# Dilated local attention inside a four-layer kernel: k and q made by halves, k padded by ScalarE, the maximum in two steps, and the sum of exponentials moved ahead of the products with v

**Trace summary.** The page is one execution under the profiler, slowest core; times in us unless marked ns, Lnnn a source line. Parts: engine busy times, 40 slices in busy tenths (PEclk is TensorE's granted clock), DMA queues, the critical chain, the costliest instruction groups (busy, mean ns, idle before and its releaser), DMA issues.

```text
span 314.9 us, 8701 instructions
## 1 busy us (share of the span) xinstructions
PE 279.6 (89%) x3340; PEld 187.3 (59%) x3347; DVE 221.4 (70%) x440; ACT 145.2 (46%) x354; POOL 151.8 (48%) x255
## 2 busy tenths in 40 slices
PE   8798799999999999999999999979886776899982
PEld 3234557777777777777787777743333563446642
DVE  0826666767676776767767676773778699889995
ACT  2004666554564546654565545614130842178511
POOL 9400047778877787778877787730000166200000
PEclk9999999999999999999999999999999978999998
DMA  7000000000000000000000000000000000000001
GB/s 269 40 0 2 0 1 2 0 0 0 0 0 0 0 0 0 0 0 0 0 0 0 0 0 0 0 4 0 0 2 0 0 2 0 1 2 0 0 2 67
DMA packets 875, 3.11 MB, mean 10 GB/s; under 512 B 96, under 2 KB 96, under 8 KB 864
## 3 DMA queue, kind: packets, MB, share of 16 engines
q1 hardware_dynamic: 864, 2.96, 2.6%
HBM read 2.44 MB, written 0.52 MB: 9 GB/s over the span
## 4 chain that ended last, share of the span: by engine, by line
PE 68%; DVE 23%; ACT 4%; issue 4%; POOL 1%; DVEq 0%; POOLq 0%; ACTq 0%
PE ps L1128 16%; PE ps L1110 9%; PE ps L1119 9%; PE ps L1138 6%; DVE arena_mem L766 4%; PE ps L1315 3%; PE ps L1346 2%; PE ps L988 2%; DVE arena_att L850 2%; PE ps L1194 2%; PE ps L1013 2%; PE ps L1239 2%; DVE uf L870 2%; PE ps L1354 1%; ACT act_u L474 1%
## 5 line engine op out<-in xcount | busy, mean ns | idle before, releaser
L988 PE MATMUL ps<-zero 128*128 128x512 bf16 x133 | 35.0, 408 | 4.6 <-DVE uf L870 2.7
L342 POOL TENSOR_TENSOR arena_mem<-arena_mem,keep_e 128x512 f32<-128x512 f32 x32 | 34.3, 1073 | 0.0
L351 POOL TENSOR_TENSOR arena_mem<-arena_mem,keep_d 128x512 f32<-128x512 f32 x32 | 33.2, 1039 | 0.0
L759 DVE TENSOR_TENSOR arena_mem<-ps,arena_mem 128x512 f32<-128x512 f32 x49 | 32.0, 681 | 0.0
L484 ACT ACTIVATE arena_mem<-ps 128x512 f32<-128x512 f32 x48 | 28.7, 597 | 7.1 <-PE ps L1128 5.0
L1128 PE MATMUL ps<-const_sb,arena_mem 128*128 128x128 f32 x192 | 31.5, 287 | 0.0
L988 PEld LDWEIGHTS ps<-zero 128*128 128x128 bf16 x139 | 13.5, 104 | 23.8 <-issue 8.2
L474 ACT ACTIVATE act_u<-ps 128x128 f32<-128x128 f32 x32 | 8.9, 278 | 34.9 <-PE ps L1110 34.9
L1119 PE MATMUL ps<-act_u,arena_mem 128*64 128x16 f32 x512 | 20.6, 211 | 2.3
L1119 PEld LDWEIGHTS ps<-act_u,arena_mem 128*64 128x64 f32 x512 | 18.0, 137 | 7.7 <-issue 6.6
L777 DVE TENSOR_TENSOR ps<-ps,eta_d 128x512 f32<-128x512 f32 x32 | 22.1, 691 | 0.0
(11 more groups left out here) (269 smaller groups left out, 646.5 us busy)
## 6 DMA issues: line engine op xcount, KB each, us to landing
param_sb<-param SPq DMA_DIRECT2D x1, 840.5 KB, 8.2
arena_conv<-band SPq DMA_DIRECT2D x1, 576.0 KB, 6.5
xs_sb<-xs SPq DMA_DIRECT2D x1, 512.0 KB, 3.4
out<-xh SPq DMA_DIRECT2D x2, 256.0 KB, 2.1
const_sb<-const SPq DMA_DIRECT2D x1, 449.5 KB, 4.0
```

Of the source, the lines that this page charges most:

```text
L342: pool.tensor_tensor(qe[:, m, :].rearrange("p (b d) -> p b d", b=8), we[:, m, :].rearrange("p (b d) -> p b d", b=8), keep_e[:, bass.ts(t, ...
L351: pool.tensor_tensor(by_pair(kept), by_pair(w), keep_d[:, bass.ts(t, J)].unsqueeze(2).broadcast_to([P, J, E1]), ALU.mult).then_inc(sem("ke ...
L759: dve.tensor_tensor(by_pair(w11 if m == 1 else we[:, m, :]), momentum(m), by_pair(qe[:, m, :]), ALU.add)\
L988: pe.matmul(ps[:, bank, :], zero_bf[:, 0:P], zero_bf[:, :], start=True, stop=True)
```

**Timings so far.**

| what | us |
|---|---|
| median of 3 runs | 319.49 (319.34 to 323.37) |
| profiled execution, own time | 316.7 |
| its span | 314.9 |
| busy: PE 279.6, DVE 221.4, POOL 151.8, ACT 145.2 | |
| attention and the residual sum, from the first k matmul to `bn_stats` | 227.60 to 270.64 |

**Reference program.**

```python
x = x + L0_conv(gn(x)); x = x + L1_memory(gn(x))
x = x + L2_attention(gn(x), W_qkv)          # the layer that changes
x = x + L3_scan(gn(x))

def L2_attention(x, W_qkv):                 # x: 8 images, 16 x 16, 64 channels, 8 heads of 8
    q, k, v = split(x @ W_qkv.T)            # each [b, c, h, w]
    k, v = unfold(k), unfold(v)             # 9 neighbours at distance 0 or 3, zeros outside
    attn = einsum('bndm,bndkm->bnmk', q, k) * scale
    attn = softmax(attn, axis=-1)           # over the 9 neighbours
    return einsum('bnmk,bndkm->bnmd', attn, v)
```

**Modification.** TensorE makes k and q half by half (k0, q0, k1, q1), each half with its own signal; v follows as before. ScalarE pads each half of k, ahead of v. VectorE no longer copies k: the first three products are made in two halves each (the first halves of all three, then the second halves), the other six whole. The maximum is taken over maps 0 to 7, then joined with map 8. The sum of exponentials and its reciprocal stand ahead of the first product with v. VectorE makes both halves of `x3`, GpSimd none, and `group_norm(2)` goes through its pieces in order. TensorE's second run of `keep_warm` waits for both halves of `x3`.

```diff
 POOL  pool.wait_ge(sem("pv_ready"), NK + 1)
-      pool.tensor_tensor(columns_first(x3[:, acc_half(0)]), bhw(acc[:, acc_half(0)], 2), bhw(xc[:, acc_half(0)], 2), ALU.add).then_inc(sem("x3_ready"), 1)
 ACT
-            act.wait_ge(sem("aqkv_done"), 3)
+            for n in range(2):
+                act.wait_ge(sem("ak_done"), n + 1)
+                act.activation(kpad[:, 2 * n:2 * n + 2, 3:3 + H, 3:3 + W], bhw(ps[:, 2 + n, :], 2), ACT.Copy).then_inc(sem("ak_ready"), 1)
+            act.wait_ge(sem("av_done"), 1)
             act.activation(vpad[:, :, 3:3 + H, 3:3 + W], bhw(psf[:, 4 * BANK:6 * BANK], J), ACT.Copy).then_inc(sem("av_ready"), 1)
 DVE
-            dve.wait_ge(sem("aqkv_done"), 1)
-            dve.tensor_copy(kpad[:, :, 3:3 + H, 3:3 + W], bhw(psf[:, 2 * BANK:4 * BANK], J)).then_inc(sem("ak_ready"), 1)
-            for n in range(NK):
+            def times_k(n, first, end):
+                cols = slice(first * HW, end * HW)
+                return dve.tensor_tensor(bhw(prod[n % 4][:, cols], end - first), bhw(psf[:, cols], end - first),
+                                         shifted(kpad[:, first:end], n), ALU.mult)
+            dve.wait_ge(sem("aq_done"), 1)
             dve.wait_ge(sem("ak_ready"), 1)
+            for n in range(3):
+                times_k(n, 0, 2)
+            dve.wait_ge(sem("aq_done"), 2)
+            dve.wait_ge(sem("ak_ready"), 2)
+            for n in range(3):
+                times_k(n, 2, J).then_inc(sem("qk_dve"), 1)
+            for n in range(3, NK):
 ...
+            dve.wait_ge(sem("qk_sum"), NK - 1)
+            link(dve.tensor_reduce(mx[:, :], scores[:, 0:NK - 1].rearrange("p k n -> p n k"), AX_X, ALU.max))
             dve.wait_ge(sem("qk_sum"), NK)
-            link(dve.tensor_reduce(mx[:, :], scores.rearrange("p k n -> p n k"), AX_X, ALU.max))
+            link(dve.tensor_tensor(mx[:, :], mx[:, :], scores[:, NK - 1, :], ALU.max))
 ...
+            dve.wait_ge(sem("exp_done"), 2)
+            link(dve.tensor_reduce(rs[:, :], ex.rearrange("p (k n) -> p n k", k=NK), AX_X, ALU.add))
+            dve.reciprocal(rs[:, :], rs[:, :]).then_inc(sem("att_ready"), 1)
             for n in range(NK):
                 times_v(n)
-                if n == 1:
-                    (the same three lines stood here)
 ...
-            dve.wait_ge(sem("pv_ready"), NK + 2)
-            link(dve.tensor_tensor(columns_first(x3[:, acc_half(1)]), bhw(acc[:, acc_half(1)], 2), bhw(xc[:, acc_half(1)], 2), ALU.add))
+            for i in range(2):
+                dve.wait_ge(sem("pv_ready"), NK + 1 + i)
+                dve.tensor_tensor(columns_first(x3[:, acc_half(i)]), bhw(acc[:, acc_half(i)], 2), bhw(xc[:, acc_half(i)], 2), ALU.add).then_inc(sem("x3_ready"), 1)
+            dve.wait_ge(sem("x3_ready"), 2)
 PE
-            project(2, par("attn_k"), xn, 1).then_inc(sem("aqkv_done"), 1)
-            project(0, par("attn_q"), xn).then_inc(sem("aqkv_done"), 1)
-            project(4, par("attn_v"), xn).then_inc(sem("aqkv_done"), 1)
+            for n in range(2):
+                normalised(1, n)
+                pe.matmul(ps[:, 2 + n, :], par("attn_k"), xn[:, n * BANK:(n + 1) * BANK], start=True, stop=True).then_inc(sem("ak_done"), 1)
+                pe.matmul(ps[:, n, :], par("attn_q"), xn[:, n * BANK:(n + 1) * BANK], start=True, stop=True).then_inc(sem("aq_done"), 1)
+            project(4, par("attn_v"), xn).then_inc(sem("av_done"), 1)
 ...
-            pe.wait_ge(sem("x3_ready"), 1)
+            pe.wait_ge(sem("x3_ready"), 2)
             keep_warm(6, 8)
```

More of the change, by code:

```diff
@@ L675, in group_norm @@
             def group_norm(n):
-                for j in (2, 3, 0, 1) if n == 2 else range(J):
-                    if n == 2 and j == 0:
-                        dve.wait_ge(sem("x3_ready"), 1)
+                for j in range(J):
                     src = x3 if n == 2 else xc
@@ L839, in _ @@
             dve.tensor_scalar(wout[0:C, :], par("out_w")[0:C, 0:C], par("ln_gamma")[0:C], None, ALU.mult).then_inc(sem("wout"), 1)
-            dve.wait_ge(sem("pool_set"), POOL_SET["kv"] - 1)
-            dve.wait_ge(sem("aqkv_done"), 1)
-            dve.tensor_copy(kpad[:, :, 3:3 + H, 3:3 + W], bhw(psf[:, 2 * BANK:4 * BANK], J)).then_inc(sem("ak_ready"), 1)
-            dve.wait_ge(sem("ak_ready"), 1)
-            dve.wait_ge(sem("aqkv_done"), 2)
-            for n in range(NK):
+            def times_k(n, first, end):
[3 more added lines that the diff above has]
+            dve.wait_ge(sem("aq_done"), 1)
+            dve.wait_ge(sem("ak_ready"), 1)
+            for n in range(3):
[5 more added lines that the diff above has]
+            for n in range(3, NK):
                 if n >= 4:
                     dve.wait_ge(sem("qk_sum"), n - 3)
-                dve.tensor_tensor(bhw(prod[n % 4], J), bhw(psf[:, 0:2 * BANK], J), shifted(kpad, n), ALU.mult).then_inc(sem("qk_dve"), 1)
+                times_k(n, 0, J).then_inc(sem("qk_dve"), 1)
             scores = psf[:, 2 * BANK:2 * BANK + NK * P].rearrange("p (k n) -> p k n", k=NK)
+            dve.wait_ge(sem("qk_sum"), NK - 1)
+            link(dve.tensor_reduce(mx[:, :], scores[:, 0:NK - 1].rearrange("p k n -> p n k"), AX_X, ALU.max))
             dve.wait_ge(sem("qk_sum"), NK)
-            link(dve.tensor_reduce(mx[:, :], scores.rearrange("p k n -> p n k"), AX_X, ALU.max))
+            link(dve.tensor_tensor(mx[:, :], mx[:, :], scores[:, NK - 1, :], ALU.max))
             for first, end in EXP_PARTS:
@@ L876, in add_even @@
                 dve.tensor_tensor(acc[:, :], acc[:, :], prod[3], ALU.add).then_inc(sem("even_sum"), 1)
+            dve.wait_ge(sem("exp_done"), 2)
+            link(dve.tensor_reduce(rs[:, :], ex.rearrange("p (k n) -> p n k", k=NK), AX_X, ALU.add))
+            dve.reciprocal(rs[:, :], rs[:, :]).then_inc(sem("att_ready"), 1)
             for n in range(NK):
                 times_v(n)
-                if n == 1:
-                    dve.wait_ge(sem("exp_done"), 2)
-                    link(dve.tensor_reduce(rs[:, :], ex.rearrange("p (k n) -> p n k", k=NK), AX_X, ALU.add))
-                    dve.reciprocal(rs[:, :], rs[:, :]).then_inc(sem("att_ready"), 1)
                 if n in (5, 7):
```

**Predicted.** VectorE was taken to pace the attention stage. The terms -1.52, -0.76, -2.14, +0.3 and +0.2 sum to -3.9 us, taking the median from 319.49 to 315.6 us, range 313.2 to 318.6.

**Outcome.** The kernel now needs 1.2% less time.

The changed kernel has a median of 314.71 us over 4 runs (313.43 to 315.54), the kernel before 319.41 over the 4 runs beside it (317.77 to 323.37); the ratio is 0.9884, 95% interval 0.9852 to 0.9915. That is 4.7 us or 1.5% less at the medians; forecast were 3.9 us and 1.2%. The median of the kernel before includes one slow run (323.37); the ratio leaves it out and says 1.2%, 3.7 us.

The account below looks back on a forecast made before the run.

Parts of the forecast that it names:

- What bounds the stage: Attention stage: VectorE sets the pace, so time saved on it moves the end one for one unless another engine becomes late.
- the five terms: Attention stage: k and q by halves -1.52, maximum -0.76, sum of exponentials -2.14, GpSimd's adds +0.3, x3 halves +0.2 us.
- k by halves: Products with k: half-products start 1.72 us sooner, halves cost 0.20 more than wholes, net -1.52 us.
- the rival of a late pad: Front of the stage: ScalarE's pad takes twice as long, 0.5 us of the gain is lost, time 316.1; no separate chance.
- The maximum: Last product with k to the subtraction: reducing eight maps at once hides the ninth sums, 2.32 us become 1.56, -0.76.
- The sum of exponentials: Ahead of the first product with v: 3.10 us move into a 2.19 us idle stretch, first product 0.96 later, net -2.14.
- The rival of a larger gain: Sum of exponentials at L854's price, x3 at 0.69 us a half: -5.3 us, time 314.2; chance 0.11.
- GpSimd's adds: Products with v: first even sum on VectorE meets GpSimd's second add for about 0.5 us, not 0.3; +0.3 us.
- Both halves of x3 on VectorE: Last multiplications to `bn_stats`: two halves at 1.0 us each, 3.2 us instead of 2.98, +0.2 us.
- The clock ahead of `norm_group`: Rival: TensorE's clock falls in two waits, `norm_group` 1.2 us late; price 1.2 to 2.9, time about 317.5; chance 0.17.
- the second gap of the rival: In the clock rival (chance 0.17): TensorE waits after the first 16 `keep_warm` until both halves of x3 are there.
- the rival called slower: Scan layer's projections at half clock: 5.45 us for 16 passes become 10.9, plus 5.4, time 321.0; chance 0.04.

Follow-up runs that it names:

- the experiment on neighbouring columns: Changed kernel with the sum of exponentials taken over nine neighbouring columns instead of the nine maps: sum 1.35 us in place of 2.18, stage 38.24 us, -0.82.
- the kernel before with the wait: Kernel before, with GpSimd's parameter copies held until VectorE has written the convolution's padded input: median 317.11 us over 12 runs.

**Why the prediction was right.**

*What bounds the stage.* VectorE's waits were the right thing to count: each of the five terms came within 0.1 us, and each part undone gave its own term back, the sum of exponentials less the clash that it brings (1.84).

*k by halves.* Right, with a little more than forecast (1.60 or 1.56 for 1.52). ScalarE's pad took 0.63 us and lay under q0, so the rival of a late pad didn't come.

*The maximum.* Right in place and size: the ninth sums hide behind the reduction.

*The sum of exponentials.* Right that 3.1 us move into a 2.2 us gap and that the 2.19 us is the instruction's own. The rival of a larger gain supposed that GpSimd's neighbour made it; the experiment on neighbouring columns shows the stride did, and that a cheaper sum is worth the 0.83 forecast for it.

*GpSimd's adds.* The clash was foreseen as 0.5 us of overlap, and the first even sum went from 1.36 to 1.65.

*Both halves of x3 on VectorE.* Right as a small loss, 0.18. The 1.0 taken for a half was 1.04 alone and 0.96 in a row.

*The clock ahead of `norm_group`.* The delay did not come: half clock behind the last product did, but the 24 matmuls on zeros were done 0.41 us ahead of `norm_group`, and the projections took 5.52 us as before. At half clock the first 16 lasted until x3 was there, so the second gap of the rival was missing; with k and q whole again it was there (1.19 us), and the cover was 0.42 us all the same. Without those matmuls the price is 7.0 us in the profile, 5.5 at the medians, not 1.2 to 2.9; the 5.4 of the rival called slower was nearer. The Trainium skill's page "TensorE: Matmul & The Clock Gate", Part 1, says that the low clock is the resting state and that activity lifts it. The fall behind a gap is what the runs show. That activity lifts the clock agrees with the changed kernel, where 23 matmuls on zeros had it at 1.00 from 269 us on; where they were left out it took until 285 us, with TensorE busy from 271.2 on.

*The median* fell 0.8 us more than the sum, the ratio's 3.7 us are 0.2 less, and its interval, 2.7 to 4.7 us, holds the 3.9. The start, the same code in both, came 2.5 us later in one profile than in the other, so the difference of two medians of four runs can't be read closer. No step of the sum was off by that much. By the time alone the rival of the larger gain (314.2) was nearer to 314.71 than the forecast; it is the stage that decides against it, with 3.98 us gained and not 5.3.

*The forecast time, 315.6,* owes something to luck. Its base of 319.49 was a high draw: in the four later sets of 7 to 16 runs the kernel before has medians of 317.77 to 318.32, from which the same sum gives some 314. Nor do the 0.3% by which the prediction lets runs of one kernel differ hold here: the changed kernel's four runs differ by 2.1 us, 0.7%.

**What to carry to other kernels.**

A stage paced by one engine can be predicted to a tenth of a microsecond by counting that engine's waits and what it does between them, if each moved instruction keeps its own price; move work into its waits and count by how much the work is longer than the wait. Before pricing an instruction by a neighbour of the same shape, look at how both are read: through a stride in SBUF the same reduction cost 1.6 times as much. And read a small change by its stage, between two rows of the trace: here the start scattered by more than half of what the change was worth.

**What the runs showed of the hardware that was not expected.**

- A reduction of 1152 fp32 elements took 1.35 us read in a row from SBUF, 2.18 us with a stride of 128 elements from SBUF (both sums), and 1.36 us with that stride from PSUM (a maximum). Writing 512 elements with a stride of 16 took 1.04 us, in a row 0.68.
- Without the 24 matmuls on zeros, the half clock outlasted 14 us of nearly unbroken work on TensorE: from 271.2 to 285 us it stayed at 0.50, through eight transposes, five `keep_warm` matmuls and most of the projections. In the changed kernel 23 `keep_warm` matmuls, begun at half clock at 263.2, had it back at 1.00 from 269 on.
- The same start took 2.5 us more in one execution than in another: GpSimd's first copy, which waits for the parameters' load, began at 9.46 us and not at 10.34, its copies ran beside VectorE's instructions on two SBUF inputs (0.75 us later to the convolution), and TensorE then went through the convolution at half clock (0.52 from 16 to 19 us; 1.71 us). Either came without the other too: half clock without the clash in the kernel before with the wait, and the clash, 0.8 us, at full clock in the kernel with the maximum over nine again.
